# Spreading late loads over the convolution's pairs, and 20 more idle products on PE, in a convolution, mixing and MLP kernel

**Profiler page.** One profiled execution on the slowest core, in us unless ns is written; L12 is line 12 of the kernel. 1 busy time (PEld: TensorE's weight loads), 2 busy tenths in 40 slices (PEclk: granted clock), 3 DMA queues, 4 the chain that ended last, 5 costly groups with the idle time before them and its releaser, 6 DMA issues.

```text
span 1098.6 us, 18818 instructions
## 1 busy us (share of the span) xinstructions
PE 1053.7 (96%) x6116; PEld 926.8 (84%) x6116; DVE 265.0 (24%) x519; ACT 405.5 (37%) x627; POOL 484.9 (44%) x301
## 2 busy tenths in 40 slices
PE   3859899999999999999999999999999999999997
PEld 3636688889989999888889989999888989989996
DVE  8233212212222222222212222222222212222222
ACT  7001244433344334434433344334434433344331
POOL 0601554544544454445444544455454544544441
PEclk9979999999999999999999999999999999999999
DMA  9879252433333342414233333434242433333320
GB/s 342 302 241 349 103 157 71 135 97 107 99 103 111 100 121 87 133 56 144 84 116 106 99 109 94 125 93 122 80 133 69 134 96 107 99 104 109 108 66 20
DMA packets 100979, 135.49 MB, mean 123 GB/s; under 512 B 26395, under 2 KB 59420, under 8 KB 100956
## 3 DMA queue, kind: packets, MB, share of 16 engines
q1 hardware_dynamic: 100380, 135.12, 39.4%
q10 hardware_dynamic: 576, 0.08, 0.1%
HBM read 118.11 MB, written 16.99 MB: 123 GB/s over the span
## 4 chain that ended last, share of the span: by engine, by line
PE 92%; SPq 3%; DVE 2%; DMA 2%; issue 1%; ACT 0%; DVEq 0%
PE ps L944 45%; PE ps L986 26%; PE ps L954 7%; PE ps L916 5%; PE ps L975 4%; PE ps L934 1%; PE ps L999 1%; PE ps L998 1%; PE ps L926 1%; SPq L208 1%; PE ps L927 1%; PE ps L929 1%; PE ps L962 1%; SPq L203 1%; DMA tr<-kpad 1%
## 5 line engine op out<-in xcount | busy, mean ns | idle before, releaser
L944 PE MATMUL ps<-wg_hi,x_hi 128*128 128x512 f32 (+2 forms) x768 | 296.5, 386 | 1.6 <-DVE x_lo L785 1.6
L944 PE MATMUL ps<-wg_hi,x_lo 128*128 128x512 f32 (+2 forms) x768 | 290.9, 379 | 0.0
L944 PE MATMUL ps<-wg_lo,x_hi 128*128 128x512 f32 (+2 forms) x768 | 290.8, 379 | 0.0
L454 POOL TENSOR_TENSOR bst<-braw,bst 128x1024 fp32r<-128x1024 f32 (+1 forms) x96 | 213.9, 2228 | 114.0 <-ACT bst L553 114.0
L944 PEld LDWEIGHTS ps<-wg_hi,x_lo 128*128 128x128 f32 x768 | 144.5, 188 | 25.5
L569 ACT ACTIVATE at_hi<-ps 128x512 fp32r<-128x512 f32 (+1 forms) x96 | 54.0, 563 | 302.8 <-PE ps L975 301.3
L944 PEld LDWEIGHTS ps<-wg_hi,x_hi 128*128 128x128 f32 x768 | 144.9, 189 | 23.7 <-issue 1.8
L944 PEld LDWEIGHTS ps<-wg_lo,x_hi 128*128 128x128 f32 x768 | 145.0, 189 | 21.6
L986 PE MATMUL ps<-wd_hi,at_hi 128*128 128x288 f32 (+1 forms) x704 | 155.3, 302 | 1.4 <-DVE at_lo L808 1.4
L986 PE MATMUL ps<-wd_hi,at_lo 128*128 128x288 f32 (+1 forms) x704 | 150.9, 296 | 0.0
L986 PE MATMUL ps<-wd_lo,at_hi 128*128 128x288 f32 (+1 forms) x704 | 150.3, 295 | 0.0
(11 more groups left out here) (142 smaller groups left out, 1089.5 us busy)
## 6 DMA issues: line engine op xcount, KB each, us to landing
braw<-in_tb SPq DMA_DIRECT2D x256, 128.0 KB, 2.7
braw<-in_tb SPq DMA_DIRECT2D x128, 96.0 KB, 2.4
adraw<-in_tad SPq DMA_DIRECT2D x128, 88.0 KB, 1.9
tr<-kpad SPq DMA_DIRECT2D x16, 512.0 KB, 6.4
xb<-in_x SPq DMA_DIRECT2D x32, 256.0 KB, 2.8
agraw<-in_ta SPq DMA_DIRECT2D x128, 64.0 KB, 1.9
bdraw<-in_tbd SPq DMA_DIRECT2D x128, 64.0 KB, 2.2
x1p<-yo SPq DMA_DIRECT2D x16, 512.0 KB, 3.7
```

Of the source, the lines that this page charges most:

```text
L454: sub(v, b_from(p, q), v.bitcast(F32), ALU.subtract).then_inc(s["blo"], 1)
L944: last = mm(bank[:, 0:n], x3s[a][:, k, :], wgs[b][:, k, o:o + n], start=(k == 0 and a + b == 0), stop=False, skip_group_check=True)
```

**Old kernel.**

| | before |
|---|---|
| time, median of three | 1099.89 us |
| profiled execution: time / span | 1100.44 / 1098.6 us |
| PE busy | 1053.7 us (96%) |
| DMA mean rate over the span | 123 GB/s |
| DMA rate from 40 to 45 us / from 55 to 60 us | 417 / 136 GB/s |
| granted clock of PE from 60 to 70 us | 0.50 |
| granted clock of PE from 130 to 134 us | 0.62 |
| granted clock of PE from 80 to 130 us | 1.00 |

**Task.**

```python
x = x + L0(x, log_dt, C, log_A_real, A_imag, D, length)   # causal convolution along t, masked by length
x = x + L1(x, cond, weights1)                             # einsum('bct,bcd->bdt', x, W[cond])
x = x + L2(x, weights2, cond)                             # the same with other weights
x = x + L3(x, W_gate, W_up, W_down, A_*, B_*, lora, 0)    # gated MLP with LoRA

# L0: K = S4D kernel (32 channels x 512 taps); y = irfft(rfft(u, 1024) * rfft(K, 1024))[:512] + u * D, times the mask
# L3: gate = x Wg' + 0.5 * B(A x); up likewise; act = silu(gate) * up; down = act Wd' + 0.5 * B(A act)
# hidden size 512, inner size 1376, rank 16, 16 adapters chosen per batch entry
```

**Change tried.** The loads of MLP weights 6 and 7, of x for pairs 10 to 15, and of the first tile are issued from inside SP's loop over the pairs, after the pair's store and Toeplitz load: weight 6 with pair 0 and 7 with pair 1, the x loads with pairs 1 to 6, and the first tile's loads with pairs 7 to 11. The register loads for them stay ahead of the loop. On PE the idle products ahead of the first tile's mixing go from 24 to 30; four more stand between mixing and transposes, and ten between the transposes and the first MLP product.

```diff
--- before.py
+++ after.py
@@ -61,7 +61,7 @@
 NTP = 4
 NUW = 6
 NWE, NUE = 6, 10
-NW_KF, NW_T, NW_MLP = 4, 40, 24
+NW_KF, NW_T, NW_MLP = 4, 40, 30
 UCOLS, VCOLS = C * UN, C * UI
 X_SB = UCOLS
 X_SBH = UCOLS + C
@@ -358,20 +358,32 @@
             sp.wait_ge(s["kout"], 32)
             for q in range(NTP):
                 load_toeplitz(sp, q)
-            for n in range(NWE, 2 * KT):
-                load_w(n)
-            for q in range(NUE, C // 2):
-                load_u(sp, q)
             sp.wait_ge(s["small"], 32)
             sp.wait_ge(s["wz"], 1)
             sp.wait_ge(s["tst"], 16)
-            load_wbd(None, entries(SP, 0, 1, NCOND, 0, GB), 0)
             here = entries(SP, 0, 0, NA, 0, GB)
-            sp.dma_start(xb[:], x[0:TN, :]).then_inc(s["x0"], 16)
-            load_ag(0, here, True)
-            load_b(0, here, 0, 0)
-            load_ad(0, here, True)
-            load_bd(0, here, True)
+            mixes = entries(SP, 0, 1, NCOND, 0, GB)
+
+            def alongside(q):
+
+                if q < 2 * KT - NWE:
+                    load_w(NWE + q)
+                if 1 <= q <= C // 2 - NUE:
+                    load_u(sp, NUE + q - 1)
+                if q == NUW - 1:
+                    for n in range(2 * KT, NW):
+                        load_w(n)
+                if q == NUW + 1:
+                    load_wbd(None, mixes, 0)
+                    sp.dma_start(xb[:], x[0:TN, :]).then_inc(s["x0"], 16)
+                if q == NUW + 2:
+                    load_ag(0, here, True)
+                if q == NUW + 3:
+                    load_b(0, here, 0, 0)
+                if q == NUW + 4:
+                    load_ad(0, here, True)
+                if q == NUW + 5:
+                    load_bd(0, here, True)
 
             def to_tile(c):
                 sp.dma_start(xa[c:P:C, :], yo[0:GB, c // 2 % 2, c % 2, :]).then_inc(s["x0"], 16)
@@ -384,9 +396,7 @@
                 store_y(q)
                 if q + NTP < C // 2:
                     load_toeplitz(sp, q + NTP)
-                if q == NUW - 1:
-                    for n in range(2 * KT, NW):
-                        load_w(n)
+                alongside(q)
 
             sp.wait_ge(s["ev"], C - 2)
             store_y(C // 2 - 2)
@@ -1001,7 +1011,9 @@
 
             keep_warm(atp, NW_MLP)
             mix(0, 0)
+            keep_warm(atp, 4)
             x3_turn(0, 0)
+            keep_warm(atp, 10)
             pe.wait_ge(s["ev"], C)
             pe.wait_ge(s["wlo"], 6)
             pe.wait_ge(s["wlv"], 2)
```

**Outcome.** Change in run time: -1.0%.

| | before | changed |
|---|---|---|
| time, median of six | 1098.93 us (1098.73 to 1100.72) | 1088.32 us (1085.80 to 1090.10) |
| ratio | | 0.990, 95% interval 0.9885 to 0.9915 |
| profiled execution: time / span | 1100.44 / 1098.6 us | 1087.75 / 1085.9 us |
| last masked copy of the convolution starts | 122.39 us | 108.15 us |
| transposes of the first tile's activations start (L975, L985 after) | 142.55 us | 128.23 us |

The change makes the kernel 10.6 us faster by the medians (1.0%); the two profiled executions lie 12.7 us apart. The interval puts the changed kernel between 1086.3 and 1089.6 us (0.9885 and 0.9915 times 1098.93).

The account below looks back on a forecast made before the run. Where the change acts, the prediction took the kernel as bound by the order of SP's queue. Its sum was 1099.9 - 16.2 + 0.8 - 0.3 = 1084.2 us, with a range of 1081.5 to 1088.0 us.

Parts of the forecast that it names:

- Main cause: In the convolution, PE stands 13.42 us for a Toeplitz load behind all late loads; convolution would end 16.2 us earlier.
- The low clock behind the stop: After PE's stop the clock stays low; at full clock 12 channels take 25.9 us, 32 take 69.1 us.
- The new stop in the convolution: In the convolution, a store behind the big weight loads lands about 1.3 us later; about 0.8 us given back.
- The idle products: First MLP products: clock may stay up, worth nearly 2 us, but PE waits longer for the adapter load; 0.3 us counted.
- The way to a slower time: Convolution becomes bound by DMA, PE stops repeatedly at low clock, 18 us come back: 1102 us; slower 0.02.

**Why the prediction was right, and where it was 4 us off.**

The prediction was 1084.2 us, faster with a chance of 0.97, with a range up to 1088.0 us. The kernel became faster; the median of 1088.32 us lies 0.3 us past the top of the range, which the measurement's interval of 1086.3 to 1089.6 us covers. The forecast was 4.1 us too low. The gain it counted was 15.7 us and the measured one 10.6 us, 5.1 us less; its base of 1099.9 us was 1.0 us above the median of six.

- **Main cause: right.** The claim was that PE stood for 13.42 us because the fifth Toeplitz load had to wait until SP had issued all the late loads. It was issued at 61.07 us before and at 42.49 us after, and the stop is gone. The new order of SP's loads without the extra idle products took 1087.56 us, the whole gain. With only the first tile's 21 small loads moved among the pairs, the 4.4 MB of weights and x left in front, and the extra idle products in place, the kernel took 1088.07 us, the same as with the full change, and PE stopped there for 1.12 us. So the cause is the 15.7 us that SP spends on issuing 21 small transfers; towards its end, from 55 to 60 us, DMA moved only 136 GB/s. The prediction named one wait where there were two from this cause: VectorE also waited 17.92 us for the store of pair 0, issued at 60.45 us behind the same loads. That alone would have held PE until 65 us, 10.7 of the 13.42 us, even with the Toeplitz load in place; no run changed one of the two without the other. The page "DMA: Bandwidth & Descriptors" of the Trainium skill, section "Queues, rings and completion order", says that SP owns one row of rings, with one ring on each of the 16 DMA engines. This case's trace agrees: from 28 to 125 us of the kernel before, 12910 of 13442 packets belong to one queue.

- **The low clock behind the stop: right.** It was counted by taking all 32 channels at 25.9 us per twelve. Before, the clock was 0.50 from 60 to 70 us, and the four channels behind the stop took 11.46 us instead of 8.87 us. In the changed kernel the clock was 1.00 in every 5 us stretch from 30 to 125 us.

- **The new stop in the convolution: right in place, too small.** The prediction charged 0.8 us because a store would land 1.3 us later behind the big weight loads, with 0.7 us of slack (these two give 0.6 us). PE stopped for 1.79 us at the twenty-first channel, and the end of the convolution moved by 14.2 us instead of 15.4 us. Two things were wrong with the term. First, it counted the 512 KB more ahead of the store and not that SP itself issues later. The three weight loads took SP 3.25 us to issue instead of 2.04 us, so the store of pair 6 went out at 69.09 us, 1.1 us after its copy had ended (67.97 us); before, it went out at once (84.26 us after a copy that ended at 84.23 us). From issue to landing it then took 11.5 us instead of 9.9 us.

  Second, it followed the store and left out the Toeplitz load of pair 10 behind it. The channel needs only the first of VectorE's two copies, which ended 1.3 us (not 0.7 us) before PE's start in the kernel before; the Toeplitz load landed 0.8 us before it. Measured from the moment at which PE reached that channel, both transfers landed 2.5 us later than before. For the Toeplitz load that is almost all issue time: from issue to landing it took 10.9 us instead of 10.8 us. It landed at 81.89 us, and PE started at 81.98 us. That the load and not the copy released PE is read from what the kernel waits for and from the two landing times. With the three weight loads issued one by one with three pairs, the stop shrank to 0.47 us.

- **The idle products: the mechanism was right, the price was not.** The prediction said that PE would only arrive sooner at its wait for the adapter load that SP issues after its register loads. It does: from the last masked copy to the transposes it takes 20.16 us before, 20.08 us changed, 20.18 us with the products alone and 20.33 us with the loads alone. The extra idle products alone, with SP's order as before, gave a ratio of 1.0003 (0.9994 to 1.0013). But the prediction counted a gain of 0.3 us, and missed that PE, waiting 2.3 us there, could lose its clock: twelve products took 4.34 us instead of 2.79 us. The profiled executions differ by 12.7 us where the sum said 15.7 us; this term (0.3 us of gain foreseen, 1.55 us of loss found) and the term of the new stop (1.2 us too small) make up those 3.0 us.

- **The other 2.1 us are scatter.** The medians lie 10.6 us apart, the profiled executions 12.7 us. The changed kernel spreads over 4.3 us (1085.8 us with a mean clock of 0.999, 1089.86 and 1090.1 us with 0.996), where before spread over 2 us. The profiles of the changed kernel and of its variants have eight stops of 1.8 to 2.7 us: at the twenty-first channel a fall of the clock followed three of four, at the transposes two of four, and each fall cost 1.55 to 1.7 us. At the start of the convolution PE waited 1.8 to 1.9 us in five of the eight profiles, and a fall followed two of them. That such falls also make the spread between executions without a profile is inferred from the clocks, not shown. The page "TensorE: Matmul & The Clock Gate" of the Trainium skill, section "What's actually happening", says that how many products of one kernel run at the low clock at its start varies from run to run. The trace fits, with the same 2.3 us wait followed by 4.34 us in one kernel and 2.79 us in another; no kernel was profiled twice here.

- **The way to a slower time did not come.** It was that the convolution becomes bound by DMA and PE stops again and again. DMA moved 404 to 413 GB/s from 55 to 80 us, and VectorE waited 28.5 us in all for stores, but PE stood only once after its first product, for 1.79 us.

Main cause of the outcome, in one sentence: the convolution ended 14.2 us earlier, because PE's stop of 13.42 us and the low clock behind it vanished when SP no longer issued the first tile's small loads ahead of the pairs' stores and Toeplitz loads (less a new stop of 1.79 us), and in the profiled execution 1.55 us of that was lost to a low clock behind a wait of 2.3 us that the extra idle products had lengthened.

**What to carry to other kernels.**

Count a queue's issue time as well as its bytes: 21 transfers of together 1.5 MB held SP for 15.7 us, more than the 4.4 MB ahead of them did (8 transfers in 8.2 us, 34.68 to 42.83 us). Issue loads for a later stage after the transfers that the running stage waits for. Before products are added to keep the clock up, look for what the engine waits on next: here the products were worth nothing (20.1 to 20.3 us from the last copy to the transposes, with or without them) until the adapter load behind that wait was issued early. In the one trace of the early load without the products that stretch took 20.2 us; the two together took it to 17.6 us and the kernel to 1084.6 us. And where the profile names an engine as the one that was waited for, look at what the program waits for: at the twenty-first channel it named VectorE, and a load ended the wait.

**What the runs showed of the hardware that was not expected.**

Behind a wait of TensorE of about 2 us the granted clock fell in some executions and not in others. Behind waits of 1.96 and 1.99 us four channels took 10.56 and 10.55 us, behind one of 1.79 us they took 8.87 us; behind one of 2.73 us twelve products kept 2.79 us, behind one of 2.30 us they took 4.34 us.

SP's issue was slower where DMA was busier. Four x loads took 5.80 us to issue in the kernel before, where DMA moved 417 GB/s from 40 to 45 us, and two took 1.07 us just ahead of them. The same three weight loads took 2.04 us in the kernel before, at 326 GB/s, and 3.25 us in the changed one, at 403 GB/s. Here a sum that takes the issue time from the emptier stretch is too low for the fuller one.
